# A decoder layer on eight cores: the order of the first batch's normalisation, weight pieces and rotations

**Profiler page.** How to read it: one execution, slowest core, us unless ns; L and a number is a source line. 1 busy time by engine, 2 the same in 40 slices (tenths; PEclk the granted TensorE clock), 3 DMA queues, 4 the chain that set the end, 5 groups by cost and what they waited for, 6 DMA issues and landing times.

```text
span 515.6 us, 10119 instructions; the slowest of 8 cores (512.5 to 515.7 us)
## 1 busy us (share of the span) xinstructions
PE 463.3 (90%) x3550; PEld 381.5 (74%) x3550; DVE 319.7 (62%) x993; ACT 278.7 (54%) x812; POOL 193.8 (38%) x189
## 2 busy tenths in 40 slices
PE   6459788699999899999999899999998999999777
PEld 6347556688778678788788778788787877887565
DVE  4757654576778455675768465675768375654356
ACT  3216676388564664276565663376565552576510
POOL 1145433154565532043465441143655441143300
PEclk9759988899999999999999999999999999999998
DMA  7921412000000000010000000000000000000000
GB/s 226 278 89 43 122 48 86 1 23 22 1 2 2 1 1 11 6 43 22 2 2 0 1 2 12 16 32 22 2 1 2 12 0 2 27 1 2 1 6 20
DMA packets 13329, 15.34 MB, mean 30 GB/s; under 512 B 2016, under 2 KB 10208, under 8 KB 13280
## 3 DMA queue, kind: packets, MB, share of 16 engines
q1 hardware_dynamic: 12864, 14.69, 9.4%
q10 hardware_dynamic: 416, 0.01, 0.0%
HBM read 13.65 MB, written 1.05 MB: 29 GB/s over the span
## 4 chain that ended last, share of the span: by engine, by line
PE 65%; DVE 11%; issue 8%; ACT 7%; POOL 4%; POOLq 0%; ACTq 0%; DVEq 0%
PE unit_ps L625 13%; PE oT_ps L820 10%; PE score_ps L786 9%; PE pT_ps L802 9%; PE unit_ps L613 8%; PE wo_ps L846 7%; PE unit_ps L635 5%; ACT probs L971 3%; POOL probs L1411 2%; DVE probs L1122 2%; ACT pT L959 1%; POOL k_sb L1393 1%; DVE swap L1151 1%; PE pT_ps L635 1%; DVE oT_lo L1291 1%
## 5 line engine op out<-in xcount | busy, mean ns | idle before, releaser
L1411 POOL TENSOR_TENSOR probs<-probs,inv_sum 128x512 f32<-128x512 f32 x128 | 132.9, 1040 | 214.3 <-DVE inv_sum L1105 214.3
L959 ACT ACTIVATE pT<-pT_ps 128x512 f32<-128x512 f32 x128 | 75.5, 593 | 15.9 <-PE pT_ps L802 15.7
L971 ACT ACTIVATE probs<-score_ps,neg_max 128x256 f32<-128x256 f32 x128 | 59.6, 477 | 45.0 <-DVE neg_max L1112 45.0
L802 PE MATMUL pT_ps<-ident,probs 128*128 128x128 f32 x512 | 79.6, 283 | 4.6 <-POOL probs L1411 4.5
L971 ACT ACTIVATE probs<-probs,neg_max 128x256 f32<-128x256 f32 x128 | 63.6, 500 | 31.4 <-DVE probs L1122 31.4
L802 PEld LDWEIGHTS pT_ps<-ident,probs 128*128 128x128 f32 x512 | 56.6, 142 | 30.9 <-issue 28.4
L820 PE MATMUL oT_ps<-pT,v_sb 128*64 128x256 f32 x512 | 70.0, 395 | 4.0 <-ACT pT L959 3.9
L1122 DVE TENSOR_SCALAR_CACHE_REDUCE probs<-score_ps,mask_add 128x256 f32<-128x256 f32 x128 | 54.2, 479 | 13.7 <-PE score_ps L786 13.4
L625 PE MATMUL unit_ps<-xs_hi,w_lo 128*128 128x256 f32 x176 | 54.4, 309 | 8.9 <-issue 8.9
L1112 DVE TENSOR_REDUCE neg_max<-score_ps 128x2 f32<-128x512 f32 x64 | 41.1, 683 | 30.6 <-PE score_ps L786 30.6
L820 PEld LDWEIGHTS oT_ps<-pT,v_sb 128*64 128x64 f32 x512 | 31.2, 136 | 28.5 <-issue 10.1
(11 more groups left out here) (198 smaller groups left out, 1108.0 us busy)
## 6 DMA issues: line engine op xcount, KB each, us to landing
landing<-dram_we SPq DMA_DIRECT2D x8, 256.0 KB, 2.7
landing<-dram_ckv SPq DMA_DIRECT2D x7, 256.0 KB, 8.5
landing<-dram_so SPq DMA_DIRECT2D x4, 256.0 KB, 8.7
landing<-dram_cq SPq DMA_DIRECT2D x4, 256.0 KB, 7.4
landing<-dram_co SPq DMA_DIRECT2D x4, 256.0 KB, 3.8
xn<-dram_ctx SPq DMA_DIRECT2D x4, 256.0 KB, 2.8
landing<-dram_sv SPq DMA_DIRECT2D x3, 256.0 KB, 7.9
x_in<-dram_x SPq DMA_DIRECT2D x3, 256.0 KB, 2.6
```

The costliest lines, as they stand in the source:

```text
L802: last = nc.tensor.transpose(pT_ps[s % 2][:, k * T + t * P:k * T + (t + 1) * P], probs[:, hs % P_BUFS, t, k * P:(k + 1) * P], ident[:])
L959: nc.scalar.activation(flat(pT[:, s % 2, :, :]), pT_ps[s % 2][:], ACT.Copy).then_inc(pT_ready.sem, 1)
L971: last = nc.scalar.activation(dst, src, ACT.Exp, bias=neg_max[:, h % STATS, t:t + 1], scale=1.0 if h < H else -1.0, accum_out=row_sum[:, h ...
L1411: nc.gpsimd.tensor_tensor(weights, weights, inv.unsqueeze(2).to_broadcast([P, NT, T]), ALU.mult).then_inc(probs_ready.sem, 1)
```

**Timings so far.**

| what | before |
| --- | --- |
| device time, median of 3 (lowest to highest) | 517.99 us (517.63 to 519.54) |
| profiled execution | 517.51 us, span of its slowest core 515.7 us |
| TensorE busy, of the span | 461.2 us, 89% |
| VectorE, ScalarE, GpSimd busy | 320.2, 278.5, 193.7 us |
| TensorE busy in 0 to 13.45 us, 13.45 to 22.47, 22.47 to 37 | 6.69, 7.50, 5.58 us |
| TensorE busy in 37 to 50 us, 50 to 62, 62 to 80, 80 to 100 | 12.12, 8.71, 13.49, 14.51 us |
| DMA share and GB/s in 13.45 to 22.47 us, 22.47 to 37 | 1.03 and 327; 0.45 and 144 |
| xs_hi of the first batch (ScalarE L914) | at 11.97 us, takes 0.58 us |
| xs_lo of the first batch (VectorE L1129) | at 12.71 us, takes 0.68 us |
| norm of the first batch (VectorE L1063, two tiles) | at 7.09 us, takes 0.73 us |
| ct_lo, a 128x512 subtraction on GpSimd (L1423) | 1.27 us |

**Reference program.**

```
x = x + attention(layernorm(x), Wq, Wk, Wv, Wo)            # 16 heads of 64, rotary on q and k
x = x + cross(layernorm(x), ctx, mask, Wq, Wkv, Wout, bout)  # 16 heads of 64
x = x + experts(layernorm(x), Wg, We, be)                  # 8 experts, the best two of each token
# rotary: re = xe*cos - xo*sin; ro = xe*sin + xo*cos        x: (32, 256, 256) f32
```

**Patch.** The slots in which the first pieces are split move from 24 to 26 and later, behind the norm (slot 25), and one piece instead of four is split ahead of xs_hi (slot 27). The first 512 columns of wq and wk, which groups 0 and 1 need, are loaded as four pieces of 256 rows by 256 columns, one for each matrix and group, so that a projection of the first groups waits for one piece and not two. The remainders of pieces 2, 4, 5, 6 and 7 go to GpSimd, that of piece 3 to VectorE behind the first rotation. The first key sum moves to GpSimd, the first query sum to VectorE. swap, which was one buffer, is two, one for K and one for Q, so that a rotation waits for the sum before last. K of group 2 is made from pieces 6 and 7 instead of 8 and 9 and stands in slot 1. In all batches, Q of group 1 moves from slot 34 of the batch before to slot 0, V of group 0 from slot 1 to 0, K of group 2 from slot 0 to 1. The loads of cos and sin move ahead by two pieces, those of the gate weights from the ScalarE queue to the end of the opening's loads on SyncE.

```diff
-FIRST = {24: 1, 25: 3, 27: 1, 28: 1, 30: 1, 32: 1, 35: 2}
+FIRST = {26: 1, 27: 1, 28: 2, 30: 2, 32: 2, 35: 2}
...
-    0: [("K", 2, 0, LATE)],
-    1: [("V", 0, 0, LATE)],
+    0: [("Q", 1, 0, LATE), ("V", 0, 0, LATE)],
+    1: [("K", 2, 0, LATE)],
...
-    34: [("Q", 1, 1, LATE)],
+    34: [],
...
+BEHIND_ROTATION = 3
...
-    "pool splits": [25, 28, 31, 34, 37, 39],
+    "pool splits": [2, 4, 5, 6, 7, 25, 28, 31, 34, 37, 39],
...
-        swap = sb("swap", [P, NC, T])
+        swap = sb("swap", [P, 2, NC, T])
...
-            for m, n in [(1, 0), (0, 0), (0, 1), (2, 0), (1, 1), (3, 0), (2, 1), (3, 1), (3, 2), (5, 0), (6, 0),
+            for g in range(2):
+                for m in (1, 0):
+                    cols = slice(g * GW, (g + 1) * GW)
+                    hi, lo = (w_[:, m, :].rearrange("p (c n) -> p c n", c=NC)[:, :, cols] for w_ in (w_hi, w_lo))
+                    out.append((matrices[m][0][:, cols].rearrange("(c p) n -> p c n", p=P), hi, lo,
+                                SCALE if m == 0 else 1.0))
+                    of.append((m, ("group", g)))
+            for m, n in [(2, 0), (1, 1), (0, 1), (3, 0), (2, 1), (3, 1), (3, 2), (5, 0), (6, 0),
...
-            return j in AT["pool splits"] and j >= WHOLE and STAGES[j][3] == 1.0
+            return j in AT["pool splits"] and STAGES[j][3] == 1.0
...
-                if j == 3:
+                if j == 1:
...
+            def wait_projection(b, kind, g):
+
+                m = {"Q": (0, 4), "K": (1, 5), "V": (2, 6)}[kind][g >= NG]
+                wait_pieces(b, (m, ("group", g)) if m < 2 and g < 2 else (m, g % NG // 2))
...
-                wait_weights(-1, 1, 0)
+                wait_projection(-1, "K", 0)
                 dim_major(pT_ps[1], xs_hi, xs_lo, 1, 0).then_inc(k_projected.sem, 1)
-                wait_weights(-1, 0, 0)
+                wait_projection(-1, "Q", 0)
                 dim_major(pT_ps[0], xs_hi, xs_lo, 0, 0).then_inc(q_projected.sem, 1)
...
                 dve.wait_ge(projected.sem, projected.at(b, off, g + 1))
-                dve.wait_ge(roped.sem, roped.at(b, off, n))
+                dve.wait_ge(roped.sem, roped.at(b, off, n - 1))
                 halves = ps.rearrange("p (c t) -> p c t", c=NC)
                 cos, sin = (table[:].unsqueeze(1).to_broadcast([P, NC, T]) for table in (cos_sb, sin_sb))
-                nc.vector.tensor_tensor(swap[:], halves, sin, ALU.mult).then_inc(sin_done.sem, 1)
-                nc.vector.tensor_tensor(rope[:, int(kind == "Q"), :, :], halves, cos, ALU.mult).then_inc(cos_done.sem, 1)
+                at = int(kind == "Q")
+                nc.vector.tensor_tensor(swap[:, at, :, :], halves, sin, ALU.mult).then_inc(sin_done.sem, 1)
+                nc.vector.tensor_tensor(rope[:, at, :, :], halves, cos, ALU.mult).then_inc(cos_done.sem, 1)
                 dve.wait_ge(sin_done.sem, sin_done.at(b, off, n + 1))
                 carry_wait()
-                nc.vector.stream_shuffle(flat(swap[:]), flat(swap[:]), [i ^ 1 for i in range(32)]).then_inc(swapped.sem, 1)
+                half = flat(swap[:, at, :, :])
+                nc.vector.stream_shuffle(half, half, [i ^ 1 for i in range(32)]).then_inc(swapped.sem, 1)
 
             def opening():
...
                 key, query = (pT_ps[i][:].rearrange("p (c t) -> p c t", c=NC) for i in (1, 0))
+                key_swap, query_swap = swap[:, 0, :, :], swap[:, 1, :, :]
                 dve.wait_ge(small_in, 32)
                 dve.wait_ge(k_projected.sem, k_projected.at(-1, 1, 1))
-                nc.vector.tensor_tensor(xn[:], key, sin, ALU.mult).then_inc(opening_key, 1)
+                nc.vector.tensor_tensor(key_swap, key, sin, ALU.mult).then_inc(opening_key, 1)
                 nc.vector.tensor_tensor(rope[:, 0, :, :], key, cos, ALU.mult).then_inc(opening_key, 1)
                 dve.wait_ge(opening_key, 1)
                 carry_wait()
-                nc.vector.stream_shuffle(flat(xn[:]), flat(xn[:]), [i ^ 1 for i in range(32)]).then_inc(opening_key, 1)
+                nc.vector.stream_shuffle(flat(key_swap), flat(key_swap), [i ^ 1 for i in range(32)]).then_inc(opening_key, 1)
                 dve.wait_ge(q_projected.sem, q_projected.at(-1, 1, 1))
-                nc.vector.tensor_tensor(swap[:], query, sin, ALU.mult).then_inc(opening_query, 1)
-                dve.wait_ge(opening_key, 3)
-                nc.vector.tensor_tensor(k_sb[:, 0, :, :], rope[:, 0, :, :], xn[:], ALU.add).then_inc(opening_key, 1)
+                nc.vector.tensor_tensor(query_swap, query, sin, ALU.mult).then_inc(opening_query, 1)
+                nc.vector.tensor_tensor(rope[:, 1, :, :], query, cos, ALU.mult).then_inc(opening_query, 1)
                 dve.wait_ge(opening_query, 1)
                 carry_wait()
-                nc.vector.stream_shuffle(flat(swap[:]), flat(swap[:]), [i ^ 1 for i in range(32)]).then_inc(opening_query, 1)
-                nc.vector.tensor_tensor(rope[:, 1, :, :], query, cos, ALU.mult).then_inc(opening_query, 1)
+                nc.vector.stream_shuffle(flat(query_swap), flat(query_swap), [i ^ 1 for i in range(32)]).then_inc(opening_query, 1)
+                dve.wait_ge(opening_query, 3)
+                nc.vector.tensor_tensor(q_sb[:, 0, :, :], rope[:, 1, :, :], query_swap, ALU.add).then_inc(opening_query, 1)
+                split_piece(BEHIND_ROTATION)
 
...
-                    for j in splits(b, s):
-                        split_piece(j)
-                    if b == -1 and s == OPENING:
-                        opening()
                     if b == -1 and s == AT["first heads"]:
                         row_maximum(0, 0, 0)
                         row_maximum(0, 1, 1)
+                    for j in splits(b, s):
+                        if j != BEHIND_ROTATION:
+                            split_piece(j)
+                    if b == -1 and s == OPENING:
+                        opening()
...
+            def opening():
+
+                pool.wait_ge(opening_key, 3)
+                nc.gpsimd.tensor_tensor(k_sb[:, 0, :, :], rope[:, 0, :, :], swap[:, 0, :, :],
+                                        ALU.add).then_inc(opening_key, 1)
+
...
-            def opening():
-
-                pool.wait_ge(opening_query, 3)
-                nc.gpsimd.tensor_tensor(q_sb[:, 0, :, :], rope[:, 1, :, :], swap[:],
-                                        ALU.add).then_inc(opening_query, 1)
...
-                    if b == -1 and s == OPENING:
-                        opening()
...
+                    if b == -1 and s == OPENING:
+                        opening()
```

More of the change, by code:

```diff
@@ L218, in layer @@
         xf_hi, xf_lo = sb("xf_hi", [P, NC, T], F32R), sb("xf_lo", [P, NC, T], F32R)
-        swap = sb("swap", [P, NC, T])
+        swap = sb("swap", [P, 2, NC, T])
         be_sb = xn[0:HD, 0, 0:D]
-        gatesT, bout_sb = swap[0:HD, 0, 0:T], swap[:, 1, 0:D]
+        gatesT, bout_sb = swap[0:HD, 1, 0, 0:T], swap[:, 1, 1, 0:D]
         with nc.sbuf_tensor("q_sb", [P, 2, NC, T], F32) as q_sb, nc.sbuf_tensor("k_sb", [P, 2, NC, T], F32) as k_sb:
@@ L502, in on_pool, with staged @@
         def on_pool(j):
-            return j in AT["pool splits"] and j >= WHOLE and STAGES[j][3] == 1.0
+            return j in AT["pool splits"] and STAGES[j][3] == 1.0
+        def staged(j):
+            stage = stages[stage_of(j)]
+            return stage.rearrange("p (c n) -> p c n", c=NC) if len(STAGES[j][1].shape) == 3 else stage
         def pieces_done(j):
@@ L552, in body @@
                         sp.wait_ge(xs_turned.sem, xs_turned.at(b, 0, 1))
-                        if b == 0:
-                            sp.wait_ge(opening_key, 4)
                         sp.dma_start(xn[:], ctx_d[b].rearrange("(c p) t -> p c t", p=P)) \
@@ L560, in body @@
                                 load_piece(j)
+                        for dst, src in ((wg_f[:], wg_d.rearrange("(c p) e -> p c e", p=P)), (iota_sb[:], iota_d)):
+                            sp.dma_start(dst, src).then_inc(gate_in, 16)
                     for kind, g, off, _ in UNITS[s]:
@@ L600, in wait_weights, with wait_pieces @@
             def wait_weights(b, m, n):
+                wait_pieces(b, (m, n))
+            def wait_projection(b, kind, g):
+                m = {"Q": (0, 4), "K": (1, 5), "V": (2, 6)}[kind][g >= NG]
+                wait_pieces(b, (m, ("group", g)) if m < 2 and g < 2 else (m, g % NG // 2))
+            def wait_pieces(b, key):
                 if b <= 0:
-                    for sem, count in pieces_done(weights_split(m, n)):
+                    for sem, count in pieces_done(weights_split(*key)):
                         pe.wait_ge(sem, count)
@@ L680, in unit @@
                 if kind in ("Q", "K", "V"):
-                    wait_weights(b, {"Q": (0, 4), "K": (1, 5), "V": (2, 6)}[kind][g >= NG], g % NG // 2)
+                    wait_projection(b, kind, g)
                 if kind == "Q":
@@ L894, in split_piece @@
                 act.wait_ge(stage_in[stage_of(j)], loads_of(j))
```

(25 more changed lines are left out.)

**Predicted.** The prediction took a chain of dependent work to bound the opening and TensorE the rest. It summed 518.0 - 16 + 1.5 + 1 = 504.5 us, with a range of 498 to 511 us.

**Effect.** The kernel now needs 2.3% less time.

The changed kernel takes 506.14 us (505.73 to 506.74, four runs) against 518.07 us: the ratio is 0.9766, with a 95% interval of 0.9744 to 0.9788, so 11.9 us or 2.3% faster. The prediction said 504.5 us in a range of 498 to 511.

What follows compares the result with a forecast made beforehand.

Steps and rivals of the forecast that it cites:

- The step of the first scores: Opening: one weight split ahead instead of four brings first scores at 15 to 16 us, not 22.50, some 7 us earlier.
- the 16 us head start at the second scores: Opening: remainders moved to GpSimd let K of group 2 start near 19 us, scores of heads 2 and 3 16 us earlier.
- The losses behind the head start: First batch: rotations and late weights cost 1 to 2 us; three batch boundaries: VectorE rotations cost up to 0.5 us each.
- The way to slower that I named: Pieces of slots 4 to 8 land no earlier, three rotations delay maxima at one boundary: 524 us; slower chance 0.02.

**Why the prediction was right, and what was off in it.**

**The main cause.** The kernel was 518 us and is 506 us because TensorE no longer idles in the opening. Before, it idled 8.9 us behind the first scores, as the next unit, K of group 2, waited for two weight remainders that stood on VectorE behind two rotations; that this order was the cause is shown by moving just these two remainders ahead of the rotations in the kernel before, where the idle fell to 0.46 us, the next scores came 10 us earlier and the kernel took 513.4 us. The other part is the first scores, 5.1 us earlier: with four weight splits put back ahead of the norm and turn, the changed kernel lost 4.4 us. From the first scores to those of heads 2 and 3 the kernel took 15.45 us before and 7.13 now, so the lead at that point was 13.5 us; 11.9 us of it arrived at the end.

**What it takes to keep the lead.** The queue order alone brought the kernel before only to 513.4 us. The changed kernel with the norm and turn behind four weight splits again took 510.6 us; with the old places of the units, 508.7; with the single swap buffer's wait put back, 527.6 us, of which some 16 us above the changed kernel are the wait and the rest goes with a granted clock of 0.81 on two cores. No single part is the change: the remainders free TensorE, the moved Q unit lets the first scores and the maxima of heads 2 and 3 run ahead of a rotation, and the second swap buffer lets three neighbouring rotations follow each other. Who writes the remainders (506.8 us with all on VectorE) and the first weight pieces cut per group (507.5 us without) are small. The exchange of the first key and query sums between GpSimd and VectorE and the moved loads of cos, sin and the gate weights were not undone by themselves; no run shows what they are worth.

**The step of the first scores: right in mechanism, 2 us too large on the slowest core.** I said that four weight splits ahead of the norm and of xs_hi, the high part of the turned input, were what delayed the first projection, and that the first scores would come at 15 to 16 us, 7 us earlier. Putting the four splits back cost 4.4 us of the kernel's time, so the mechanism holds. The scores came at 17.36 on the slowest core: its second tile of x landed late (statistics at 4.69 us), and the query sum on VectorE took 1.28 us beside GpSimd where it takes 0.69 alone. On the eight cores they came at 15.45 to 17.36 us, against 19.68 to 23.04 before; the medians are 16.0 and 21.7.

**The step that missed: the 16 us head start at the second scores.** It was 13.5 us on the slowest cores, 14.3 by the medians over the eight cores. Of the 2.5 us, some 1.9 are the first scores themselves, at 17.36 and not 15 to 16. Behind them I let K of group 2 start at 19 us, when its remainders would be ready. They were ready at 21.14, as GpSimd's took up to 1.71 us each beside VectorE and not 1.27. And this did not decide it: TensorE works in order, and Q of group 1 and V of group 0 now stand ahead of K, which started at 22.96. But it came to the second scores 1.5 us later (24.49), where I had allowed 3 us, so much of the late start was made good. Part of that stretch also ran at 1.2 GHz, the granted clock being 0.76 from 17.36 to 24.49 us. In this order of work the projections, and no longer the weights, set the second scores.

**The losses behind the head start, forecast as 1 to 2 us in the first batch and 1 us at the boundaries between batches: close in size, incomplete in cause.** On the slowest cores the lead went from 13.5 to 12.1 us in the first batch; by the medians over eight cores it went from 14.3 to 14.4, so that loss is not shown. At the three boundaries 1.5 us were lost, by either reading. The cause I gave, three adjacent rotations on VectorE, was incomplete: with the old places of the units the kernel gains 1.8 us per boundary over the changed one, 5.4 in all. That kernel differs from the one before in its steady part only by the second swap buffer, and it gains 3.9 us on it (its lead grew from 5.2 to 9.1 us). The net of the two is the 1.5 us. I had given the second buffer no term at all, and it decides the sign of the result. The closing had no term either: it was 0.9 us shorter on the slowest cores, with a granted clock of 0.95 before and 1.00 after, and about 0.9 us longer on most others.

**The way to slower that I named,** pieces that land no earlier and three rotations in a row that delay the maxima, was real in its second half, but as a matter of buffers and not of landing weights: with one swap buffer's wait it happened, in the opening and at every boundary.

**The number.** Lead of 13.5, less 1.4, less 1.5, plus 0.9 makes 11.5 us, the difference of the spans (515.7 to 504.2); the forecast was 16 less 1.5 less 1, and 504.5 us. The head start was 2.5 us too large and the closing's 0.9 us took back part of that. That the total came within 1.6 us is in part luck: the closing was longer on most cores, and of the second buffer's gain (3.9 us) and the moved units' loss (5.4 us) neither was forecast, only something near their net.

**What to carry to other kernels.**

When an engine idles, look for what it waits for in the queue of the engine that writes it, not in that engine's load: VectorE was far from full, but two 0.69 us instructions stood behind rotations that themselves waited for GpSimd. Before work is packed into neighbouring slots, count the buffers between the two engines that pass it on: with one instead of two, the same table lost some 16 us on the cores that kept their clock, more than the whole change had won. Units moved for the sake of the first batch are paid for at every batch: here 7 us were won once and 5.4 us lost in steps of 1.8, so placing them apart for the first batch is the next thing to look at. And read a lead on all eight cores: the two slowest cores alone had the closing with the wrong sign for the rest.

**What the runs showed of the hardware that was not expected.**

- VectorE and GpSimd slow each other when both work from and to on-chip memory: the sum of two 128x512 tiles on VectorE took 1.28 us beside a GpSimd subtraction and 0.69 alone, a remainder 1.75 against 0.68; a GpSimd remainder took 1.71 us beside it and 1.28 otherwise. VectorE's product from an accumulator bank stayed at 0.68 us. The ends would fit one waiting for the other, which no run tests: VectorE's remainder that began at 17.03 us ended at 18.78, 0.55 us behind the end of GpSimd's at 18.23. So with five remainders moved to GpSimd the kernel took 0.7 us less, though they were 3.4 us of VectorE's queue.
- A lower clock can hold on some cores of a launch whatever their load: in the kernel with the single buffer's wait, core 7 had a granted clock of 0.81 from 100 to 140 us with TensorE busy for 39.38 of the 40 us, where core 0 had 1.00, and their spans were 525.9 and 517.9 us. On core 7 eight score matmuls took 1.34 us, and 1.13 at the full clock. Why it fell on that core no run here shows. It is not the 1.2 GHz clock that goes with idle time. Of that one the kernel before has an example: the granted clock was 0.58 from 22.47 to 37 us, where TensorE was busy for 5.58 of 14.53 us, and 1.00 from 200 to 300 us, where it was busy for 96.75. The Trainium skill, TensorE: Matmul & The Clock Gate, section What's actually happening, says that the throttled state is the default and activity releases it; these two stretches agree with it.
